# Routed attention with keys and queries coded by node: one 128-row score product, and the diagonal in the turn

### What is the reference?

```python
def _L2_attn_ref(x, wq, wk, wv, wr, wo):   # H=16, KV=4, D=64, K_NODES=4, TOP_K=2, N=1024
    ...
    logits = (x @ wr).reshape(B, N, H, K_NODES).transpose(0, 2, 1, 3)
    tk_vals, tk_idx = jax.lax.top_k(logits, TOP_K)
    tk_w = jax.nn.softmax(tk_vals, axis=-1)
    member = jax.nn.one_hot(tk_idx, K_NODES, dtype=jnp.float32).sum(axis=-2) > 0
    m_i = member.astype(jnp.int32)
    pos = jnp.cumsum(m_i, axis=2) - m_i
    ...
    for n in range(K_NODES):
        ...
        qr = q * c + _rotate_half(q) * s
        kr = k * c + _rotate_half(k) * s
        scores = jnp.einsum('bhid,bhjd->bhij', qr, kr) * SCALE
        mk = member[..., n][:, :, None, :]
        scores = jnp.where(causal[None, None] & mk, scores, NEG)
        probs = jax.nn.softmax(scores, axis=-1)
        outs.append(jnp.einsum('bhij,bhjd->bhid', probs, v))
    outs = jnp.stack(outs, axis=3)
    gathered = jnp.take_along_axis(outs, tk_idx[..., None], axis=3)
    y = (tk_w[..., None] * gathered).sum(axis=3)
    y = y.transpose(0, 2, 1, 3).reshape(B, N, H * D)
    return y @ wo
```

### Which lines change?

Keys and queries are multiplied with codes by node, so that one product over 128 rows gives the score with the right slot of the key. A key column has two halves, each a mix of both rotations with two coefficients (code), and the query has its rotation in both halves, each times its own coefficient (q_code). GpSimd does this for each head in the attention phase, 512 columns at a time, and computes the codes in the route phase. The mask by node stays a second product with 4 rows, for two banks in two row tiles. VectorE's reduction reads the double bank of a slot directly. Slot 0 is no longer scaled by itself: VectorE adds slot 1 times a ratio, and the factor of the row goes in a diagonal matrix that GpSimd makes and TensorE turns with. In the loop of TensorE the second slot's scores stand between the two turns; scores are made four jobs ahead instead of five, and s has 6 buffers instead of 8.

```diff
-    AHEAD, EXP_AHEAD, BUFS = (4, 2, 7) if slots == 1 else (5, 3, 8)
+    AHEAD, EXP_AHEAD, BUFS = (4, 2, 7) if slots == 1 else (4, 2, 6)
+    DIAGS, ROW_TILE = 3, 32
     LAST = PAIRS * J
...
         n_keys = keys(jobs[n % J][1])
-        return [(0, 0, n_keys)] if slots == 1 else [(slot, k0, min(BANK, n_keys - k0)) for slot in range(slots) for k0 in range(0, n_keys, BANK)]
+        return [(slot, n_keys) for slot in range(slots)]
 
...
-
-            q_node = [sb(f"q_node{b}", [P, slots * L], BF16) for b in range(2)]
-            k_node = [sb(f"k_node{b}", [P, L], BF16) for b in range(2)]
+            nodes = 4
+            q_node = [sb(f"q_node{b}", [2 * ROW_TILE, slots * L], BF16) for b in range(2)]
+            k_node = [sb(f"k_node{b}", [2 * ROW_TILE, L], BF16) for b in range(2)]
+            q_raw, k_raw = sb("q_raw", [P, slots * L]), sb("k_raw", [P, 2, L])
+            q_code, k_code = sb("q_code", [P, slots * L], BF16), sb("k_code", [P, 2, L], BF16)
+            k_raw_ready, q_raw_ready, node_ready = sem("k_raw_ready"), sem("q_raw_ready"), [sem("node_ready0"), sem("node_ready1")]
+            k_coded, q_coded = [sem("k_coded0"), sem("k_coded1")], [sem("q_coded0"), sem("q_coded1")]
+            diag, diag_ready = sb("diag", [P, DIAGS, P]), sem("diag_ready")
 
         PLACES = DW // D if GROUPS > 1 else 2
...
+                    if slots > 1:
+                        q_dram, node_dram, k_dram, code_dram, q_code_dram = operands
+                        halves = [slice(half * D, (half + 1) * D) for half in range(2)]
+                        if h:
+
+                            sp.wait_ge(k_coded[1 - b], (h + 1) // 2 * 2)
+                        sp.dma_start(k_raw[:, 0, :], k_dram[:, h, :]).then_inc(k_raw_ready, 16)
+                        for half, rows in enumerate(halves):
+                            sp.dma_start(k_raw[rows, 1, :], k_dram[halves[1 - half], h, :]).then_inc(k_raw_ready, 16)
+                            code = code_dram[h * 2 * nodes + nodes + half, :]
+                            sp.dma_start(k_code[rows], bass.AP(code.tensor, code.offset, [[0, D], [2 * L, 2], [1, L]])).then_inc(k_raw_ready, 16)
+                        if h:
+
+                            sp.wait_ge(q_coded[1 - b], (h + 1) // 2 * 4)
+                        for half, rows in enumerate(halves):
+                            sp.dma_start(q_raw[rows, :].rearrange("d (s l) -> d s l", s=slots),
+                                         q_dram[:, h, :].rearrange("(s d) l -> d s l", s=slots)).then_inc(q_raw_ready, 16)
+                            code = q_code_dram[h * 2 * slots + half, :]
+                            sp.dma_start(q_code[rows, :].rearrange("d (s l) -> d s l", s=slots),
+                                         bass.AP(code.tensor, code.offset, [[0, D], [2 * L, slots], [1, L]])).then_inc(q_raw_ready, 16)
...
+                        for c in range(2):
+                            to = slice(c * ROW_TILE, c * ROW_TILE + nodes)
+                            sp.dma_start(q_node[b][to, :].rearrange("n (s l) -> n s l", s=slots),
+                                         node_dram[rows, :].rearrange("(s n) l -> n s l", s=slots)).then_inc(node_ready[b], 16)
+                            sp.dma_start(k_node[b][to, :], code_dram[h * 2 * nodes:h * 2 * nodes + nodes, :]).then_inc(node_ready[b], 16)
...
+            def code_k(h, i):
+
+                b, at = h % 2, slice(i * BANK, (i + 1) * BANK)
+                if i == 0:
+                    pool.wait_ge(k_raw_ready, 16 * 5 * (h + 1))
+                    if h >= 2:
+
+                        pool.wait_ge(scored, units_before[first_job(h // 2 - 1, b) + NT])
+                pool.tensor_tensor(kT[b][:, at], k_raw[:, 0, at], k_code[:, 0, at], ALU.mult)
+                pool.tensor_tensor(k_raw[:, 1, at], k_raw[:, 1, at], k_code[:, 1, at], ALU.mult)
+                pool.drain()
+                pool.tensor_tensor(kT[b][:, at], kT[b][:, at], k_raw[:, 1, at], ALU.add).then_inc(k_coded[b], 1)
+
+            def code_q(h, i):
+
+                b, at = h % 2, slice(i * BANK, (i + 1) * BANK)
+                if i == 0:
+                    pool.wait_ge(q_raw_ready, 16 * 4 * (h + 1))
+                pool.tensor_tensor(qT[b][:, at], q_raw[:, at], q_code[:, at], ALU.mult).then_inc(q_coded[b], 1)
+
+            def diagonal(n):
+
+                b, qt = jobs[n % J]
+                pool.wait_ge(factored, n + 1)
+                if n >= DIAGS:
+
+                    pool.wait_ge(turned, turned_before[n - DIAGS + 1])
+                pool.tensor_scalar(diag[:, n % DIAGS, :], S.ident[:], factor[:, n % BUFS, 0:1], slot_weight(2 * (n // J) + b)[:, qt, 0:1], ALU.mult, ALU.mult).then_inc(diag_ready, 1)
+
...
+                for h in range(2):
+                    for i in range(2):
+                        code_k(h, i)
+                    for i in range(4):
+                        code_q(h, i)
+                    values(0, h)
+                for n in range(LAST):
+                    diagonal(n)
+                    coming, step = (n - AHEAD) // NT + 2, (n - AHEAD) % NT
+                    if n >= AHEAD and coming < heads:
+                        if step < 2:
+                            code_k(coming, step)
+                        elif step < 6:
+                            code_q(coming, step - 2)
+                    coming = n // NT + 1
+                    if n % NT == 2 and 2 <= coming < heads:
+                        values(coming // 2, coming % 2)
 
         @block.tensor
         def _(pe):
-            pe.wait_ge(zeroed, 2)
...
+                        pe.wait_ge(k_coded[b], (n // J + 1) * 2)
+                        pe.wait_ge(q_coded[b], (n // J + 1) * 4)
+                        pe.wait_ge(node_ready[b], (n // J + 1) * 16 * 4)
...
-                        halves = [slice(c * D, (c + 1) * D) for c in range(slots)]
-                        for c, half in enumerate(halves):
-                            pe.matmul(banks[:, c, 0:w], qT[b][half, at:at + P], kT[b][half, k0:k0 + w], start=True, stop=False)
-                        for c, half in enumerate(halves):
-                            mm = pe.matmul(banks[:, c, 0:w], q_node[b][half, at:at + P], k_node[b][half, k0:k0 + w], start=False, stop=True)
+                    chunks = [(j, min(BANK, w - j)) for j in range(0, w, BANK)]
+                    for j, m in chunks:
+                        mm = pe.matmul(banks[:, j // BANK, 0:m], qT[b][:, at:at + P], kT[b][:, j:j + m], start=True, stop=(slots == 1))
+                    if slots > 1:
+                        for j, m in chunks:
+                            rows = slice(j // BANK * ROW_TILE, j // BANK * ROW_TILE + nodes)
+                            mm = pe.matmul(banks[:, j // BANK, 0:m], q_node[b][rows, at:at + P], k_node[b][rows, j:j + m], start=False, stop=True)
                     mm.then_inc(scored, 1)
 
...
+                    if slots > 1:
+                        pe.wait_ge(diag_ready, n + 1)
...
-                    mm = pe.transpose(turn_bank(use)[:, j * P:(j + 1) * P], s[:, n % BUFS, 0, kt * P:(kt + 1) * P], S.ident[:])
+                    into, block_s = turn_bank(use)[:, j * P:(j + 1) * P], s[:, n % BUFS, 0, kt * P:(kt + 1) * P]
+                    if slots == 1:
+                        mm = pe.transpose(into, block_s, S.ident[:])
+                    else:
+                        mm = pe.matmul(into, block_s, diag[:, n % DIAGS, :], start=True, stop=True)
                 mm.then_inc(turned, 1)
...
                     scores(n + AHEAD, 0)
-                    if slots > 1:
-                        scores(n + AHEAD, 1)
                 turn(n, 0)
+                if n + AHEAD < LAST and slots > 1:
+                    scores(n + AHEAD, 1)
                 turn(n, 1)
                 if n:
...
-            def others(n, slot):
-
-                for i, (its, _, w) in enumerate(units(n)):
-                    if its == slot:
-                        use = units_before[n] + i
-                        act.wait_ge(scored, use + 1)
-                        if use >= 2:
-                            act.wait_ge(unit_read, use - 1)
-                        act.activation(other[:, use % 2, 0:w], unit_banks(use)[:, 1, 0:w], ACT.Copy).then_inc(other_ready, 1)
...
-            def scale(n):
-
-                act.wait_ge(factored, n + 1)
-                x = s[:, n % BUFS, 0, 0:keys(jobs[n % J][1])]
-                act.activation(x, x, ACT.Copy, scale=factor[:, n % BUFS, 0:1]).then_inc(scaled, 1)
...
-                for slot in range(slots):
-                    if n + EXP_AHEAD < LAST:
-                        exp(n + EXP_AHEAD, [slot])
-                    if slots > 1 and n + AHEAD < LAST:
-                        others(n + AHEAD, slot)
-                    copy_out(n, slot)
-                if slots == 1:
-                    copy_out(n, 1)
+                for i in range(2):
+                    if n + EXP_AHEAD < LAST and i < slots:
```

(143 more changed lines are left out.)

45 lines of the change are left out of this document (12 added, 33 removed).

### What does the profiler show before the change?

The page is one execution under the profiler, slowest core; times in us unless marked ns, Lnnn a source line. Parts: engine busy times, 40 slices in busy tenths (PEclk is TensorE's granted clock), DMA queues, the critical chain, the costliest instruction groups (busy, mean ns, idle before and its releaser), DMA issues. The chain is left out here.

```text
span 2901.4 us, 53327 instructions; the slowest of 8 cores (2884.3 to 2901.4 us)
## 1 busy us (share of the span) xinstructions
PE 2179.5 (75%) x18304; PEld 1409.9 (49%) x18304; DVE 2026.0 (70%) x5408; ACT 1717.0 (59%) x3945; POOL 767.8 (26%) x759
## 2 busy tenths in 40 slices
PE   5999948773997423358888888886947488888886
PEld 3555626552554222224444444445735255666665
DVE  4999647764996599857877877773124377777775
ACT  3999637762885122247777777772313266666664
POOL 1000045531000088900000000000010566666662
PEclk7999869996998566679999999998976699999998
DMA  3222020001000012330111111201000211111100
GB/s 109 68 67 67 21 74 20 16 14 55 17 17 15 22 58 73 87 82 24 46 43 27 46 34 36 53 1 59 1 19 2 90 41 33 48 55 48 33 18 14
DMA packets 85141, 119.70 MB, mean 41 GB/s; under 512 B 12813, under 2 KB 62778, under 8 KB 83674
## 3 DMA queue, kind: packets, MB, share of 16 engines
q1 hardware_dynamic: 84618, 115.76, 14.5%
q0 software_dynamic: 256, 0.52, 0.1%
HBM read 78.10 MB, written 24.58 MB: 35 GB/s over the span
## 5 line engine op out<-in xcount | busy, mean ns | idle before, releaser
L589 PE MATMUL l2a_att_ps<-l2a_att_kT,l2a_att_qT 64*128 64x512 f32 (+3 forms) x1536 | 338.2, 521 | 79.8 <-DVE l2a_att_s L729 56.6
L589 PEld LDWEIGHTS l2a_att_ps<-l2a_att_kT,l2a_att_qT 64*128 64x128 f32 x1536 | 126.4, 187 | 206.7 <-DVE l2a_att_s L729 136.0
L729 DVE TENSOR_TENSOR l2a_att_s<-l2a_att_ps,l2a_att_other 128x512 f32<-128x512 f32 (+3 forms) x384 | 202.2, 550 | 25.5 <-ACT l2a_att_other L665 18.5
L734 DVE CUSTOM_DVE_ANT_0 l2a_att_s<-l2a_att_s,mask 128x128 f32<-128x128 f32 (+7 forms) x256 | 194.3, 759 | 34.1 <-issue 0.5
L670 ACT ACTIVATE l2a_att_pT<-l2a_att_ps 128x128 f32<-128x128 f32 (+2 forms) x192 | 94.1, 490 | 180.1 <-PE l2a_att_ps L605 180.1
L665 ACT ACTIVATE l2a_att_other<-l2a_att_ps 128x512 f32<-128x512 f32 (+3 forms) x384 | 176.7, 488 | 35.8 <-PE l2a_att_ps L591 32.9
L654 ACT ACTIVATE l2a_att_s<-l2a_att_s,l2a_att_least 128x128 f32<-128x128 f32 (+7 forms) x256 | 197.4, 771 | 0.0
L558 POOL COPY l2a_att_weight<-l2a_weight 128x16 f32<-128x16 f32 x16 | 3.3, 206 | 647.3 <-PE l2a_att_ps L622 647.1
L734 DVE CUSTOM_DVE_ANT_0 l0a_att_s<-l0a_att_ps,l0a_att_bias 128x1024 f32<-128x1024 f32 x128 | 155.4, 1215 | 11.1 <-DMA l0a_att_bias<-l0a_vec 10.9
L654 ACT ACTIVATE l0a_att_s<-l0a_att_s,l0a_att_least 128x1024 f32<-128x1024 f32 x128 | 148.7, 1162 | 17.1 <-DVE l0a_att_least L734 17.0
L1115 PE MATMUL l3f_layers_ps<-l3f_layers_wqkv,l3f_layers_hT 128*128 128x512 f32 x288 | 148.6, 641 | 13.1 <-DMA l3f_layers_wqkv<-in_L_ffn_Wqkv 13.1
(11 more groups left out here) (512 smaller groups left out, 5935.9 us busy)
## 6 DMA issues: line engine op xcount, KB each, us to landing
l2a_att_qT<-l2a_q SPq DMA_DIRECT2D x32, 512.0 KB
l0a_att_bias<-l0a_vec SPq DMA_DIRECT2D x16, 960.0 KB
l3f_layers_wqkv<-in_L_ffn_Wqkv SPq DMA_DIRECT2D x6, 1536.0 KB, 8.5
l2a_q<-l2a_route_q_stage SPq DMA_DIRECT2D x8, 1024.0 KB, 5.3
l2a_k<-l2a_route_k_stage SPq DMA_DIRECT2D x8, 1024.0 KB, 5.3
l2a_att_kT<-l2a_k SPq DMA_DIRECT2D x16, 512.0 KB
l3f_layers_vm<-l3f_layers_v SPq DMA_DIRECT2D x24, 260.0 KB, 3.2
l2f_w<-in_L_ffn_W SPq DMA_DIRECT2D x2, 2048.0 KB
```

The costliest lines, as they stand in the source:

```text
L589: pe.matmul(banks[:, c, 0:w], qT[b][half, at:at + P], kT[b][half, k0:k0 + w], start=True, stop=False)
L729: dve.tensor_tensor(x[:, k0:k0 + w], banks[:, 0, 0:w], other[:, use % 2, 0:w], ALU.min).then_inc(unit_read, 1)
L734: dve.tensor_tensor_reduce(x, source, add, 1.0, 3.0e38, ALU.add, ALU.min, least[:, n % BUFS, slot:slot + 1]).then_inc(done, 1)
```

### How fast was the old version?

| what | before |
|---|---|
| time, median of 3 | 2910.01 us (2903.66 to 2979.68) |
| the profiled execution: its time / its span | 2903.19 us / 2901.4 us |
| clock granted to TensorE, mean | 0.884 on the slowest core (0.883 to 0.889) |
| busy in the span: PE / PEld / DVE / ACT / POOL | 2179.5 / 1409.9 / 2026.0 / 1717.0 / 767.8 us |
| first score product of the routed attention starts | at 1259.50 us of the span |
| window 1259 to 1966 us: busy PE / DVE / ACT / POOL | 605.10 / 558.08 / 513.38 / 10.65 of 707 us |
| code products (L591) in the routed attention | 127.2 us busy |

### What happened to the run time?

New time over old: 0.9885, so faster.

| | before | after |
|---|---|---|
| median of the runs | 2944.85 us (2903.66 to 3005.42) | 2873.92 us (2872.81 to 2926.19) |
| the profiled execution: its time / its span | 2903.19 / 2901.4 us | 2873.87 / 2872.1 us |
| granted clock, slowest core | 0.884 | 0.879 |

The ratio is 0.9885, 95% interval 0.9857 to 0.9914: 33 us less.

What follows compares the result with a forecast made beforehand. The prediction took TensorE to bound the routed attention. Its terms, -53 - 35 - 15 + 49 + 12 + 12 + 3, summed to -27 us, giving 2883 us, range 2840 to 2940.

Steps and rivals of the forecast that it cites:

- TensorE bounds the stage: Routed attention: TensorE sets the pace, busy 259 of 300 us and 306 of 355 us in two windows, VectorE close behind.
- 53 us back from the score banks: Score products: nearly all of their 56.6 us wait for VectorE to free banks goes, about 53 us saved.
- 35 us from the order: Second slot's scores between a tile's two turns hide about 35 of 44.9 us waiting for ScalarE to empty the turn bank.
- Nothing from one 128-row score product in place of two of 64 rows: Score products: the two half-height products already streamed side by side, so one 128-row product saves nothing per column.
- 15 us from code products side by side: Code products of long tiles now run side by side on TensorE, about 15 us less.
- 49 us for the full product in the turn: Turns as float32 products with the scaled diagonal: some 0.085 us more for each of 576 blocks, 49 us more.
- 12 us for a later first turn: Start of the attention: the first turn waits for GpSimd's coding of both first heads and comes 12 us later.
- 12 us for turns that wait for diagonals: GpSimd's coding of keys between two diagonals may stall a turn in some heads, 12 us in all.
- 3 us for the route phase: Route phase before the attention: grows by about 3 us.

### Why was the prediction nearly right in its time, and wrong in its reasons?

**The main cause.** The kernel went from 2903 to 2874 us because the second slot's scores were put between the two turns, which took both waits off TensorE; the coding by node, which is nearly all of the diff, cost most of that gain again, above all by the full product in the turn. With those lines alone moved in the kernel before, it took 2818.05 us in one profiled execution and 2813.22 us in another (ratios 0.9724, interval 0.9639 to 0.9808, and 0.9669, interval 0.9571 to 0.9767), with TensorE's waits for the score banks down from 56.6 to 8.1 us and for the turn bank from 44.9 to 5.6 us. With the full float32 product in the turn added to that, and nothing else, it took 2878.56 us, 4.7 us over the whole change's 2873.87 us and with the same ratio (0.9882 and 0.9885). And with the second slot's scores put back ahead of both turns, the changed kernel took 2929.05 us, more than the kernel before.

The prediction was 2883 us with a range of 2840 to 2940, the time was 2874 us, and the forecast gain of 27 us compares with 33 us. Point by point:

- *TensorE bounds the stage.* Right, and more so after: 664.9 us busy of 678.8. Making the turns transposes with the identity again in the changed kernel took 75.2 us off TensorE and 60.3 us off the stage.
- *53 us back from the score banks, since ScalarE's copies and VectorE's minimum are gone.* The amount was right and the reason was not the one that mattered: this is the step that failed. The coding does remove this wait: in the changed kernel with the old order it did not come back. But the new order removes 48.5 of the 56.6 us with those engines doing all their work as before. Two causes were each enough, and the prediction gave the credit to the expensive one. Taken as a sum of separate terms, it would have had the order alone save 35 us; it saves 85 to 90 us.
- *35 us from the order, by hiding the emptying of the turn bank.* The wait fell by 43.5 us, of which a new one of 9.2 us for the bank of sums took some back, so 35 was a fair size for this wait; the order's worth as a whole was far larger: putting the old order back cost the changed kernel 55 us, and it brought the kernel before 85 to 90 us.
- *Nothing from one 128-row score product in place of two of 64 rows.* Nearly right, but it was a small loss: counted on core 3 from the start of each group of products to the start of the next, with the waits left out, the score products took 277 us of the stage before and 292 us after, 15 us more.
- *15 us from code products side by side.* Right: 15 us of the stage, 17 us busy, when both code products of a long job were put in one row tile. Against the kernel before, by the same count, they took 72 us for 94, 22 us less.
- *49 us for the full product in the turn.* The mechanism was right, the size too small: 75 us of TensorE's busy time in the changed kernel and 72 us in the kernel before with the new order, 0.13 us a block and not 0.085. Of these the stage felt 60 and 65 us, since TensorE waited less in exchange. Both prices of the prediction were off: 0.165 us a block came from the busy time of four transposes, which includes the end of the last, and from start to next start the four took 0.59 us, 0.15 each; and 0.25 us a block came from the value product, where four blocks turned by a full product took 1.09 us, 0.27 each. In the changed kernel, with a 128-row score product behind the turn, the two were 0.50 and 1.00 us, the same difference.
- *12 us for a later first turn.* It did not come: measured from the end of the route phase, the first turn is 1.9 us earlier. The 1.98 us of a GpSimd operation was read in the route phase; here the most of them take 1.15 us, with means of 1.15 to 1.48 by line. What did come is a first score product that starts 5.9 us later after the route phase.
- *12 us for turns that wait for diagonals.* TensorE waited 1.9 us for one diagonal, once. GpSimd waited for TensorE instead, 54.9 us in all.
- *3 us for the route phase.* None: 257.3 us for 257.9.

So the sum came near the truth by luck, with errors that cancel. On core 3, by the count from start to start, the forecast was too dark by 14 us on TensorE's waits (90 us fewer, where -88 and +12 for diagonals had been put), by 6 us on the start, by 4 us on the route phase and by 7 us on the code products; it was too bright by 10 us on the turns (155 us for 96 before), by 15 us on the score products and by 1.5 us on the value products. -27 - 14 - 6 - 4 - 7 + 10 + 15 + 1.5 is -31, and -30.5 us was measured there from the start of the route phase to the end of the attention. The total of the waits, 88 us, was right (TensorE's idle time fell by 89.9 us); what they were owed to was not.

*The clock.* It did not move: 0.99 in the stage before and after, the upper of its two levels (2.4 GHz) in nearly all of it. The Trainium skill, "TensorE: Matmul & The Clock Gate", part 4, says of transposes that the clock gate does not count them as busy time in the same way; here 1.00 was granted from 1300 to 1600 us of the kernel before, with transposes between the products, and from 1300 to 1900 us of the changed kernel, with full products, so no difference came from it.

*GpSimd's port.* The Trainium skill, "GPSIMD Engine Reference", section 8, says that GpSimd shares its SBUF interfaces with VectorE and contends with instructions of two SBUF inputs. The trace is in line with it: in jobs in which GpSimd coded keys, VectorE's addition of two slots of 768 columns took 1728 ns, where it took 1019 ns in the kernel before. TensorE felt little of it: its waits for VectorE's copies of the sums were 9.2 us in all, for 0.4 us before.

### What carries over to other kernels?

When the bounding engine waits at two places in its loop, first try another order of its own instructions: here two moved lines were worth 85 to 90 us, and the whole diff with them, some 340 changed lines, 33 us. Where a change makes other engines lighter and also moves the order, run the order alone before crediting the rest, since a wait can be removed twice and paid for only once. Work that is moved off engines with slack onto the engine that bounds the stage is a bad trade: 162 us less on VectorE and 228 us less on ScalarE could take only what idle time TensorE had left, 18.8 us of the stage with the new order alone for 13.9 us with the coding too, while 72 to 75 us more on TensorE for the turns were 60 to 65 us of time.

### What did the runs show of the hardware that I had not expected?

The order of products also changes how closely they follow each other. With the same instructions, TensorE was busy for 664.9 us in the changed kernel and for 689.7 us with the old order (window of the stage, core 3, old order, 1256.5 to 1997.1 us):

```profile
1256.50:1997.10 740.60, 689.71 (x3456) 415.46 (x3457) 410.42 (x1024) 286.00 (x704) 313.56 (x294) 0.99 0.30 65
```

Timeline of PE in that kernel, old order (core 1):

```profile
1505.02 1.77 PE L652 MATMUL l2a_att_ps<-l2a_att_kT,l2a_att_qT 128*128 128x512 f32 x4
1506.73 0.38 PE L656 MATMUL l2a_att_ps<-l2a_att_k_node,l2a_att_q_node 4*128 4x512 bf16 x2
1507.04 1.16 PE L676 MATMUL l2a_att_ps<-l2a_att_diag,l2a_att_s 128*128 128x128 f32 x8
1508.89 0.49 PE L676 MATMUL l2a_att_ps<-l2a_att_diag,l2a_att_s 128*128 128x128 f32 x2 [0.69 <-ACT l2a_att_pT L728]
```

The four instructions of the second slot take 1.71 us from their start to the code product (1505.02 to 1506.73), where in the new order, right after a turn, they take 1.61 us (1484.38 to 1485.99). And a turn of four blocks counts as busy for its full 1.16 us when a wait follows it, where in the new order the next product starts 0.99 us after it. By an estimate from these rows, 0.10 us in each of 128 jobs and 0.17 us at each of some 62 waits are 23 of the 25 us. This and the wait of 42.6 us are what the old order costs the changed kernel. In the kernel before the busy time did not depend on the order (610.8 and 609.4 us), and why is left open.

GpSimd's operations with two inputs and VectorE's addition of the two slots slow each other. In the kernel before the time of that addition grew evenly with its length; in the changed kernel it does not (groups by shape, DVE after):

```profile
L786 DVE SCALAR_TENSOR_TENSOR l2a_att_s<-l2a_att_s,l2a_att_ratio 128x768 f32<-128x768 f32 x16 | 27.6, 1728 | 1.5
L786 DVE SCALAR_TENSOR_TENSOR l2a_att_s<-l2a_att_s,l2a_att_ratio 128x512 f32<-128x512 f32 x16 | 25.5, 1592 | 1.5
L786 DVE SCALAR_TENSOR_TENSOR l2a_att_s<-l2a_att_s,l2a_att_ratio 128x1024 f32<-128x1024 f32 x16 | 20.6, 1284 | 1.5
```

768 columns took 1019 ns before and 1728 ns after, 512 took 742 and 1592 ns, while 1024 took 1275 and 1284 ns. The lengths that suffer are those of the jobs in which GpSimd codes keys; that it is the cause was read from the traces and not run by itself. With the turns as transposes, which moves the engines against each other in time, the same additions of 512 columns took 939 ns and those of 768 columns 1731 ns. On GpSimd's side a diagonal took 0.48 us beside short operations of VectorE (1278.64) and 1.51 us beside an addition of 1024 columns (1279.27), 0.915 us on average; that addition itself took its usual 1.28 us. Some of it reached TensorE (core 3, changed kernel):

```profile
1507.87 1.15 POOL L585 TENSOR_TENSOR l2a_att_k_raw<-l2a_att_k_raw,l2a_att_k_code 128x512 f32<-128x512 f32 x1
1508.09 1.75 DVE L786 SCALAR_TENSOR_TENSOR l2a_att_s<-l2a_att_s,l2a_att_ratio 128x768 f32<-128x768 f32 x1
1509.87 0.29 DVE L800 COPY l2a_OT<-l2a_att_ps 64x128 f32<-64x128 f32 x1
1510.22 1.74 PE L693 MATMUL l2a_att_ps<-l2a_att_pT,l2a_att_v 128*64 128x128 f32 x14 [0.36 <-DVE l2a_OT L800]
```

VectorE's copy of the sums now stands behind the addition, so the value product waits for both: 0.2 to 1.6 us, 16 times, 9.2 us in all. Most of these waits come behind a slow addition, but one of 0.46 us (at 1926.46) came behind one of the usual 1.02 us, so the copy's new place is a cause by itself; what share the slow additions have was not run.
